# Node numbers of the read-back comparison in a PSUM bank

## What was changed

A view of 128 columns of the PSUM tile `filled_ps` gets a copy of the node numbers `iota`. `back_hots` takes the node numbers as an argument; the calls made while scattering goes on pass the PSUM view, those after the last scatter keep the SBUF tile. `filled_ps` is otherwise written by one matmul, after the last region's scatter positions are known.

```diff
@@ -1580,6 +1580,7 @@
             filled_ps = ps("p2_filled_ps", [P, REGIONS, NT])
             back_ps = ps("p2_back_ps", [P, 2, NB])
+            iota_ps = filled_ps[:, :, :].rearrange("p r b -> p (r b)")[:, 0:P]
@@ -2054,6 +2055,7 @@
                     dve.tensor_copy(last_h[:, :], last_f[:, :])
+                    dve.tensor_copy(iota_ps, iota)
@@ -2116,10 +2118,10 @@
-                    def back_hots(n, k, loads):
+                    def back_hots(n, k, loads, nodes=iota):
                         dve.wait_ge(back_in[k], loads * 16)
                         dve.wait_ge(back_summed, n + (BACK - 1))
-                        dve.tensor_tensor(back_hot[:, k % 2, :, :], iota[:, :].unsqueeze(1).to_broadcast([P, K, P]),
+                        dve.tensor_tensor(back_hot[:, k % 2, :, :], nodes.unsqueeze(1).to_broadcast([P, K, P]),
                                           back[:, k, :, P:P + 1].to_broadcast([P, K, P]), ALU.is_equal
                                           ).then_inc(back_hot_made, 1)
@@ -2157,7 +2159,7 @@
                                     back_hots(first_back + k, k, c - (region_from[region] + 1) + (
-                                        (region - 1) * (per - 1) + 1))
+                                        (region - 1) * (per - 1) + 1), iota_ps)
```

## The program it belongs to

```python
# layer 0: normalised neighbour sum
x = layernorm(x + relu(segment_sum(deg_inv[src, dst] * x[src], dst)))
# layer 1: idx_i = src (receiver), idx_j = dst
xs = softplus(x)
u = softplus(xs @ Wi.T + bi)
msg = softplus(xs[idx_j] @ Wj.T + bj) * (edge_attr_64 @ Wg.T)
u = u + segment_sum(msg, idx_i)
for k in range(3):
    u = u + softplus(softplus(u) @ W1[k].T + b1[k]) @ W2[k].T + b2[k]
out = layernorm(x + gate * xs + softplus(u) @ Wv.T + bv)
```

## Where the time went without the edit

| | |
|---|---|
| time, median of 3 runs (lowest, highest) | 7165.46 us (7154.27, 7166.27) |
| profiled execution: own time, span | 7157.31 us, 7155.2 us |
| busy: PE, PEld, DVE, ACT, POOL | 6441.1, 4779.0, 5004.5, 2429.4, 4850.4 us |
| mean granted TensorE clock | 0.911 of full speed |
| scatters (L1832): count, busy, idle before | 3128, 3177.5 us, 1049.0 us (930.6 "issue") |
| comparison with node numbers (L2122): count, busy, mean | 500, 615.3 us, 1231 ns |
| index of the scatter (L2107): idle before, of it for a scatter's landing | 456.6 us, 435.9 us |

### One profiled run, no edit

The page is one execution under the profiler, slowest core; times in us unless marked ns, Lnnn a source line. Parts: engine busy times, 40 slices in busy tenths (PEclk is TensorE's granted clock), DMA queues, the critical chain, the costliest instruction groups (busy, mean ns, idle before and its releaser), DMA issues. The chain is left out here.

```text
span 7155.2 us, 155723 instructions
## 1 busy us (share of the span) xinstructions
PE 6441.1 (90%) x41379; PEld 4779.0 (67%) x41379; DVE 5004.5 (70%) x19601; ACT 2429.4 (34%) x4587; POOL 4850.4 (68%) x4852
## 2 busy tenths in 40 slices
PE   3999999999998999999999999989999999998755
PEld 2666666666665777777777777777777777777623
DVE  8677777777776777766666666666666676666687
ACT  2555555556554333321112111111111111110154
POOL 3777777777775777777777777777777777772000
PEclk5999999999998999998889889998898898998887
DMA  5444444444444333335554444544545455556511
GB/s 171 145 122 137 123 136 126 133 129 129 132 127 128 112 112 112 114 98 152 142 143 144 133 142 142 147 137 136 142 141 144 129 147 142 142 148 190 159 54 38
DMA packets 557552, 944.50 MB, mean 132 GB/s; under 512 B 152813, under 2 KB 351722, under 8 KB 556938
## 3 DMA queue, kind: packets, MB, share of 16 engines
q1 hardware_dynamic: 378154, 574.21, 28.7%
q0 software_dynamic: 179296, 369.11, 16.6%
HBM read 576.33 MB, written 359.99 MB: 131 GB/s over the span
## 5 line engine op out<-in xcount | busy, mean ns | idle before, releaser
L1832 POOL DMA_INDIRECT sorted_rows<-p_out,p_sidx x3128 | 3177.5, 1016 | 1049.0 <-issue 930.6
L1210 POOL DMA_INDIRECT wgot<-y_parts,widx x1650 | 1593.0, 965 | 563.1 <-issue 502.1
L1292 PE MATMUL wdense_ps<-yb,wcounts 128*128 128x384 bf16 x8036 | 1653.7, 326 | 0.9 <-issue 0.9
L1440 ACT CAST wcounts<-wcounts_ps 128x686 bf16<-128x686 f32 x1476 | 1245.6, 844 | 870.4 <-PE wcounts_ps L1246 847.3
L1884 PE MATMUL p_back_ps<-p_back_hot,p_back 128*128 128x128 f32 x8000 | 1111.8, 298 | 33.2 <-DVE p_back_hot L2122 31.9
L1292 PEld LDWEIGHTS wdense_ps<-yb,wcounts 128*128 128x128 bf16 x8036 | 786.4, 98 | 458.9 <-issue 2.3
L1884 PEld LDWEIGHTS p_back_ps<-p_back_hot,p_back 128*128 128x128 f32 x8000 | 1021.5, 208 | 96.8 <-DVE p_back_hot L2122 41.8
L2087 DVE TENSOR_SCALAR p_hot<-p_ends_ps,p_wbase 128x512 f32<-128x512 f32 x782 | 585.1, 748 | 630.8 <-PE p_ends_ps L1860 598.3
L1868 PE MATMUL p_filt_ps<-p_wg,p_attr 64*128 64x128 f32 x6256 | 1009.5, 307 | 0.5 <-DMA p_attr<-in_attr_t 0.5
L1868 PEld LDWEIGHTS p_filt_ps<-p_wg,p_attr 64*128 64x128 f32 x6256 | 846.7, 207 | 185.4 <-issue 183.1
L1877 PE MATMUL p_values_ps<-p_window,p_hot 128*128 128x128 f32 x6256 | 932.3, 297 | 2.0 <-ACT p_window L2245 2.0
(11 more groups left out here) (250 smaller groups left out, 6243.3 us busy)
## 6 DMA issues: line engine op xcount, KB each, us to landing
p_back<-sorted_rows SPq DMA_DIRECT2D x500, 516.0 KB
p_attr<-in_attr_t SPq DMA_DIRECT2D x782, 128.0 KB
sorted_rows<-zeros SPq DMA_DIRECT2D x39, 2515.5 KB
sorted_rows<-p_out,p_sidx POOLq DMA_INDIRECT x3128
wgot<-y_parts,widx POOLq DMA_INDIRECT x1650
p_rows<-rows_tab SPq DMA_DIRECT2D x782, 2.0 KB
y_parts<-yb SPq DMA_DIRECT2D x7, 1344.0 KB, 5.7
p_window_in<-v_tab SPq DMA_DIRECT2D x131, 64.0 KB
```

The source lines that it names most:

```text
L1210: pool.indirect_dma_start(out=got[:, par, t, :], out_offset=None, in_=y_parts, in_offset=bass.IndirectOffsetOnAxis(ap=idx[:, par, t:t + 1] ...
L1292: m = pe.matmul(sums_ps[:, par, 0:3 * P], counts[:, at, :], yb[:, at, :, :].rearrange("p n f -> p (n f)"), start=at == 0, stop=at == 2 * Y ...
L1440: act.copy(counts[:, half * YH:(half + 1) * YH, 2 * j * SPAN:(2 * j + 2) * SPAN].rearrange("p b (t d) -> p t b d", d=SPAN), counts_ps[:, b ...
L1832: pool.indirect_dma_start(out=sorted_rows, out_offset=bass.IndirectOffsetOnAxis(ap=sidx[:, g, k:k + 1], axis=0), in_=rows[:, g, k, :], in_ ...
```

## Expected

The prediction took GpSimd's scatters to bound the read-back stage: 0.044 us less on each of 2470 scatters gives 109 us, for an expected 7055 us, between 7015 and 7115 us.

## On the chip

Faster: a run takes 1.7% less time than it did.

The changed kernel takes 7033.11 us (median of 4 runs, 7031.59 to 7033.81) against 7160.41 us for the kernel before beside it (4 runs, 7154.27 to 7166.27). The ratio is 0.9828, with a 95% interval of 0.9816 to 0.9839: 127 us less.

The account below looks back on a forecast made before the run.

Parts of the forecast that it names:

- What bounds the stage: From about 3222 to 6504 us, GpSimd's scatters set the pace, 1980 of 2000 us taken; TensorE, waiting 162.1 us, does not.
- 1.329 us for a scatter: GpSimd's time per scatter during read-back, from 1505 scatters in 2000 us: 1541.8 us busy and 438.4 us of own idle.
- The main cause: Node comparisons with two SBUF inputs hold scatters (1.81 us against 0.97 us); node numbers in PSUM remove the hold.
- this pair: Two scatters: one starting 0.26 us into the node comparison takes 1.81 us, one 0.05 us into the product 0.97 us.
- The size: Scatters during read-back drop from 1.024 to 0.980 us, 0.044 us each over 2470 scatters: 109 us gained.
- the 2470 scatters of the prediction's sum: Scatters expected in the read-back stretch of some 3280 us, at 1505 per 2000 us.
- the bucket comparison (L2076): Keeps two SBUF inputs, so still counted as holding; if it cost nothing, scatters at 0.969 us would give 136 us.
- VectorE has slack: During read-back, the node comparison's own duration should stay near 1.23 us, and VectorE has time to spare.
- 50 to 60 us left: Gain remaining if TensorE or late transfers take a part back.
- The way to a slower time that it named: Repeated PSUM read stretches comparisons past 1.23 us, hold stays, clock drops from 0.91; about 7190 us; slower given chance 0.03.

## Review

### Why the prediction was right

**What bounds the stage.** The prediction said that GpSimd's scatters (the indirect DMAs of L1832) set the pace while read-back and scattering run side by side, and that TensorE does not. Both hold. With half of TensorE's read-back matmuls that run beside scatters left out of the old kernel, TensorE was busy for 115.4 us less, and the kernel took 7182.37 us against 7160.41 us: no gain at all. And in the changed kernel the scatters' busy time fell by 124.9 us and the span by 123.9 us. One figure of this step is off without harm to the sum: 1.329 us for a scatter is 2000 us over 1505 scatters; the 1980 us that it named give 1.316 us, and the difference is GpSimd's other waits.

**The main cause.** The prediction said that a comparison with both inputs in SBUF holds the scatters, and that one input in PSUM ends the hold. That is what happened: a read-back comparison with both inputs in SBUF kept a scatter that started during it from going on until the comparison was over. Before, scatters that started 0.2 to 0.4 us into a comparison took 0.81 us longer than the usual 0.969 us, those that started 0.8 to 1.0 us into it 0.19 us longer; in the changed kernel 327 scatters started in the first 1.0 us of a comparison and ran no longer at all. Those holds added up to 111.2 us between 3222 and 6340 us, and the kernel got 127 us faster. Two runs separate the hold from VectorE's work: an extra comparison ahead of each one, as long in both runs, brought the kernel to 7224.71 us with two SBUF inputs and to 7120.51 us with one of them in PSUM; the scatters were busy for 3245.4 us in the first and for 3053.7 us in the second, as in the changed kernel (3052.6 us). What the second run took above the changed kernel's 7033.11 us is nearly all idle time of GpSimd, 84 us more, and no hold. The page "SBUF — State Buffer" of the Trainium skill, section "Who interferes with whom", states the rule: a VectorE instruction with two SBUF inputs contends with a GpSimd instruction that reads SBUF, since its second input comes through the read interface that both share. The traces agree: held with two SBUF inputs, none of 327 held with one of them in PSUM. Which of the scatter's reads of SBUF is held, that of its row numbers for one, was not isolated.

The prediction had one scatter as evidence that an input in PSUM ends the hold: it started 0.05 us (0.055 in the trace) into the product, an instruction with one input in PSUM, and took 0.97 us. That this pair could tell anything was luck: in the same trace 42 scatters that started up to 0.045 us into a comparison with two SBUF inputs took 0.97 us too, and only those that started later were held. The trace of the old kernel bears the reading out on firmer ground: 197 scatters started 0.1 to 0.5 us into a product, and none of them ran more than 0.02 us over.

**The size.** The prediction took 0.980 us, the mean of a scatter in the stage without read-back, as what would be left, and came to 109 us. That term was a little too high: the mean in the read-back stage is now 0.974 us, so a scatter lost 0.050 us, not 0.044, and over the 2470 scatters of the prediction's sum that is 124 us. A part of the difference is the bucket comparison (L2076), which has two SBUF inputs in both kernels and was expected to hold as before: scatters caught by it ran 21.1 us over before and 12.4 us after. So the time, 7033 us, came out 22 us under the forecast of 7055 us and inside its range; some 5 us of these are the old kernel itself, 7160.41 us beside the changed one and 7165.46 us when the forecast was made.

**Its side remarks.** "VectorE has slack" was true of the change, which adds nothing to VectorE's work, but the slack is small: an extra comparison with one input in PSUM ahead of each one, 484 us more of VectorE work with scatters as short as now, cost 87 us. Nothing of the gain was taken back by TensorE or late transfers, which the prediction priced at 50 to 60 us left: the idle time before scatters stayed at 1049 us before and 1048 us after. The way to a slower time that it named, a PSUM read that stretches the comparison, did not come about: it takes 1224 ns, and the granted clock in the read-back stage rose from 0.90 to 0.92.

### What to carry to other kernels

An instruction can cost time on an engine that it never talks to. Where one engine is nearly full and the mean of its instructions is above their median, sort the long ones by what the other engines had under way when they started: a lengthening that falls one for one with the start offset points to a hold until the other instruction's end, and here moving one of two SBUF inputs into PSUM ended it without making the instruction itself any shorter. The gain to expect is the hold that the trace adds up, not a share by the number of instructions changed: moving two of the four comparisons of a chunk took 28% of it and gave 34% of the gain. An added dummy instruction tests such a cause only beside a twin of equal length without the suspected property.

### What the runs showed of the hardware that was not expected

The traces look as if a scatter needs what the comparison holds only near its start. When the comparison comes second, neither waits: in the kernel before, 188 comparisons started 0.1 to 0.9 us after a scatter did, none of them took more than 1.23 us, and none of these scatters more than 0.98 us. Only where the two start almost together does the comparison lose a little, 1.30 us at the most. Timeline of the kernel before:

```profile
4502.17 1.29 DVE L2122 TENSOR_TENSOR p_back_hot<-iota_w,p_back 128x1024 f32<-128x1024 f32 x1
4502.21 0.97 POOL L1832 DMA_INDIRECT sorted_rows<-p_out,p_sidx  x1 [0.30 <-DVE p_sidx L2107]
```

Here the scatter was not held, and the comparison took 1.29 us instead of 1.23. The page "SBUF — State Buffer" of the Trainium skill says, in the section "SBUF: two separate sides", that of a GpSimd instruction and a VectorE instruction with two SBUF inputs the one that starts first has the shared pair for the whole instruction and the other blocks fully. For a comparison that comes first the traces agree: a held scatter ended 0.84 us after the comparison did. For a scatter that comes first they do not, since the 188 comparisons did not wait for its end.

The hold seems to depend on how the two engines fall into step. In the kernel before, a wait of VectorE for a scatter's landing ended just ahead of 234 of the comparisons, and the 396 comparisons beside scatters cost 124.9 us of scatter time, 0.32 us each (what came along at the bucket comparison included). With an extra comparison of two SBUF inputs ahead of each one of the changed kernel, VectorE waited for landings much less, 54.3 us from 4000 to 6000 us against 276.6 us:

```profile
L2110 DVE TENSOR_SCALAR p_sidx<-p_spot_row 128x4 int32<-128x4 f32 x369 | 69.5, 188 | 70.3 <-DMA sorted_rows<-p_out,p_sidx 54.3
```

The scatters were busy for 192.8 us more than in the changed kernel, so each of these extra comparisons cost 192.8 / 396 = 0.49 us. That the step is the reason was not tested by itself.

Less work for TensorE came with a lower granted clock: 0.81 in the window of 4000 to 5000 us with half of the read-back matmuls left out of the old kernel, 0.90 with all of them, and 0.92 in the changed kernel, where TensorE waits least. Its busy time in that window fell only from 911.46 to 876.84 us, though it ran 5062 matmuls and not 6032.
